# A gated scan with attention over its states: merged score projection, new order of the engines' instructions

**Profiler page.** One profiled execution on the slowest core, in us unless ns is written; L12 is line 12 of the kernel. 1 busy time (PEld: TensorE's weight loads), 2 busy tenths in 40 slices (PEclk: granted clock), 3 DMA queues, 4 the chain that ended last, 5 costly groups with the idle time before them and its releaser, 6 DMA issues.

```text
span 82.5 us, 2896 instructions
## 1 busy us (share of the span) xinstructions
PE 75.7 (92%) x1017; PEld 69.0 (84%) x1017; DVE 57.8 (70%) x272; ACT 55.9 (68%) x220; POOL 33.3 (40%) x81
## 2 busy tenths in 40 slices
PE   6999999999999999999999999999999489999900
PEld 2376789999999999899999999999899379899800
DVE  0363878888788788887888788878888969643500
ACT  4152669898989989899899898998981412222310
POOL 6800445554564465544654556446520022500000
PEclk9999999999999999999999999999999999999995
DMA  0579601115215215211511111111111200049894
GB/s 14 157 207 287 158 5 32 44 35 169 54 32 153 58 43 131 74 45 57 147 35 48 51 40 36 41 48 46 32 47 35 53 8 0 8 127 269 236 258 135
DMA packets 11583, 7.12 MB, mean 86 GB/s; under 512 B 1185, under 2 KB 10658, under 8 KB 11570
## 3 DMA queue, kind: packets, MB, share of 16 engines
q1 hardware_dynamic: 11330, 6.76, 29.3%
q0 software_dynamic: 96, 0.07, 0.5%
q10 hardware_dynamic: 144, 0.13, 0.5%
HBM read 2.76 MB, written 2.10 MB: 59 GB/s over the span
## 4 chain that ended last, share of the span: by engine, by line
PE 87%; ACT 3%; DVE 3%; issue 2%; DVEq 0%; ACTq 0%
PE bank L546 29%; PE bank L534 18%; PE bank L657 9%; PE bank L515 9%; PE bank L644 5%; PE bank L494 5%; PE bank L508 4%; PE bank L636 4%; PE bank L525 2%; DVE bank L378 1%; PE bank L521 1%; ACT hT L273 1%; DVE gz L373 1%; DVE leak_h L368 1%; ACT bank L268 1%
## 5 line engine op out<-in xcount | busy, mean ns | idle before, releaser
L242 POOL TENSOR_TENSOR x1T<-zT,hT 128x128 f32<-128x128 f32 x31 | 14.2, 457 | 26.7 <-ACT hT L273 26.7
L534 PE MATMUL bank<-hT,WhT 128*128 128x64 f32 x124 | 24.3, 278 | 0.4 <-ACT hT L273 0.2
L373 DVE SCALAR_TENSOR_TENSOR gz<-bank,zT 128x64 f32<-128x64 f32 x64 | 14.3, 224 | 10.2 <-ACT bank L268 9.1
L534 PEld LDWEIGHTS bank<-hT,WhT 128*128 128x128 f32 x124 | 18.5, 189 | 1.8 <-ACT hT L273 1.4
L268 ACT ACTIVATE bank<-bank 128x64 f32<-128x64 f32 x64 | 13.7, 215 | 4.1 <-PE bank L534 2.9
L368 DVE TENSOR_TENSOR leak_h<-hT,leak_tile 128x64 f32<-128x64 f32 x62 | 16.2, 262 | 0.0
L273 ACT ACTIVATE hT<-bank 128x64 f32<-128x64 f32 x64 | 14.3, 223 | 2.6 <-DVE bank L378 0.5
L378 DVE TENSOR_TENSOR bank<-leak_h,gz 128x64 f32<-128x64 f32 x64 | 14.9, 233 | 1.1
L279 ACT ACTIVATE q_all<-bank,cols 128x128 f32<-128x128 f32 x32 | 15.0, 480 | 0.0
L237 POOL COPY x_by_group<-x1T 128x128 f32<-128x128 f32 x32 | 13.4, 419 | 3.0 <-DVE x1T L413 1.0
L286 ACT ACTIVATE k_all<-bank,cols 128x128 f32<-128x128 f32 x29 | 14.0, 484 | 0.2
(11 more groups left out here) (78 smaller groups left out, 86.3 us busy)
## 6 DMA issues: line engine op xcount, KB each, us to landing
v_rows<-v_nat SPq DMA_DIRECT2D x32, 64.0 KB
x_nat<-in_x_dram SPq DMA_DIRECT2D x7, 256.0 KB, 3.2
out_dram<-x_nat SPq DMA_DIRECT2D x7, 256.0 KB, 3.0
x_nat<-in_x_dram SPq DMA_DIRECT2D x2, 128.0 KB, 2.8
out_dram<-x_nat SPq DMA_DIRECT2D x2, 128.0 KB, 2.9
W_sb<-in_L_cond_W_dram ACTq DMA_DIRECT2D x1, 128.0 KB, 2.9
wv_sb<-in_L_cond_Wv_dram SPq DMA_DIRECT2D x1, 128.0 KB, 3.1
wq_sb<-in_L_cond_Wq_dram SPq DMA_DIRECT2D x2, 64.0 KB, 3.1
```

The source lines that it names most:

```text
L242: pool.tensor_tensor(x1T[:, t, :], zT[:, t, :], hT[:, t, :], ALU.add).then_inc(x1_ready, 1)
L373: dve.scalar_tensor_tensor(out=half(gz, c), in0=ps_th[c], scalar=1.0, in1=half(zT[:, t, :], c), op0=ALU.add, op1=ALU.mult).then_inc(gz_rea ...
L534: pe.matmul(of_step(ps_u[c], t), WhT[:, :], half(last, c), start=False, stop=True, skip_group_check=True).then_inc(u_ready[c], 1)
```

**Starting point.**

| | before |
|---|---|
| median of 3 runs | 84.21 us |
| profiled execution, own time | 84.31 us |
| its span | 82.5 us |
| granted clock of TensorE, mean | 0.988 |
| TensorE busy | 75.7 us (92%), 1017 instructions |
| VectorE busy | 57.8 us (70%), 272 |
| ScalarE busy | 55.9 us (68%), 220 |
| GpSimd busy | 33.3 us (40%), 81 |
| DMA | 7.12 MB, mean 86 GB/s |

**Reference program.**

```python
def scan(h_t, z, W, b, alpha):           # h_t [128,128], z = x
    Wh, Wz = W[:, :D], W[:, D:]
    def step(h, z_t):
        gate = sigmoid(h @ Wh.T + z_t @ Wz.T + b)
        h_new = tanh(h * (1 - alpha) + gate * z_t)
        return h_new, h_new
    ...
def attention(X1, X2, ...):              # per batch, 32 x 32 scores
    X1e = broadcast X1 over the 32 steps
    Q1 = X1e @ Wq1 + bq1;  K1 = X1e @ Wk1 + bk1
    Q2 = X2 @ Wq2 + bq2;   K2 = X2 @ Wk2 + bk2
    V = concat([X1e, X2]) @ Wv + bv
    A = softmax(Q2 K2^T * s) - alpha * softmax(Q1 K1^T * s)
    return A @ V
x = x + scan(cond, x, W, b, alpha)
x = x + attention(cond, x, ...)
```

**Change tried.** The score is (x1 Wq + bq)(x1 Wk + bk)^T. The change builds M = Wq Wk^T, the column Wk bq, the row term Wq bk and the constant bk.bq once, in the first steps of the scan. q becomes x1 M + Wk bq, and the scores take x1 itself in k's place. The row term rides as a 129th column of v's projection, is transposed once after the scan, and goes into the softmax's offset: top = max + row, offset = row - top. k's projections and evictions are gone. q is projected for two steps at once, three steps back, and v three steps back. The small softmax moves from after the scan to steps 8 to 15. The engines' instructions within a step are reordered, and so are the first residuals, outputs and their copies. Three filler matmuls of 512 columns stand after the scan.

```diff
-    LAG = 2
+    Q_LAG = 3
+    V_LAG = 3
+    A1_STEP = 8
-    OUT_BY_ACT = (0, 2, 4, 6, 8)
+    OUT_BY_ACT = (0, 1, 2, 3, 5, 7)
-        wv_sb = sb("wv_sb", [D, 2, D])
+        wqkT = sb("wqkT", [D, 2 * D + 2])
+        qk_sb = sb("qk_sb", [D, D + 3])
+        wv_sb = sb("wv_sb", [D, 2 * D + 1])
-        k_all = sb("k_all", [D, G, GI, T])
-        v_nat = sb("v_nat", [B, T, D])
+        v_nat = sb("v_nat", [B, T, D + ROW_PAD])
...
# GpSimd, ahead of its steps
+            pool.wait_ge(ld_cols, 3 * DMA)
+            pool.tensor_copy(bk_wide[:, :], bk2_col.broadcast_to([D, B])).then_inc(bk_made, 1)
...
# ScalarE, the steps
             for t in range(T):
-                if t >= 1:
-                    state(t - 1, 1)
                 gate(t, 0)
-                if t >= LAG + 1:
-                    keep_k(t - LAG - 1)
+                if t % PAIR == 0 and t >= PAIR and t + PAIR < T:
+                    z_copy(t + PAIR)
+                if t == 3:
+                    act.wait_ge(qk_done, 1)
+                    act.activation(qk_sb[:, :], ps_qk[:, 0:D + 3], ACT.Copy).then_inc(qk_ready, 1)
+                    act.wait_ge(qk_ready, 1)
+                if t % PAIR == 1 and t >= Q_LAG + 2:
+                    keep_q(t - Q_LAG - 1)
                 gate(t, 1)
                 state(t, 0)
-                if t >= LAG + 1:
-                    keep_q(t - LAG - 1)
-                if t % PAIR == 0 and t + PAIR < T:
-                    z_copy(t + PAIR)
-            state(T - 1, 1)
+                if t == 0:
+                    z_copy(PAIR)
+                if t == 1:
+                    act.wait_ge(wqk_turned, 2)
+                    act.activation(wqkT[:, 0:2 * D], ps_wqk, ACT.Copy).then_inc(wqk_ready, 1)
+                if t == 4:
+                    keep_q(0)
+                if t % PAIR == 1 and t >= Q_LAG + 2:
+                    keep_q(t - Q_LAG)
...
+                state(t, 1)
+            keep_q(T - 3)
             keep_q(T - 2)
             keep_q(T - 1)
...
-            for c in range(NCH):
+            for c in range(NCH - 1):
                 exp(c)
-            for n in range(len(OUT_PARTS)):
-                if n in OUT_BY_ACT:
-                    keep_out(n)
+            keep_out(0)
+            exp(NCH - 1)
+            for n in OUT_BY_ACT[1:]:
+                keep_out(n)
...
# VectorE: scan() and leak() stay; v with its 129th column; after the scan
-            keep_k(T - LAG - 1)
+            for t in range(T - V_LAG, T - 1):
+                keep_v(t)
             for c in range(CH):
                 dve.wait_ge(h_ready[c], T)
             dve.tensor_tensor(x1T[:, T - 1, :], ...)
...
             keep_v(T - 1)
+            dve.wait_ge(v_kept, T)
+            dve.transpose(row_term[:, :], v_nat[:, :, D]).then_inc(row_ready, 1)
...
+            def offset(c):
+                dve.wait_ge(max_ready, c + 1)
+                dve.wait_ge(row_ready, 3)
+                dve.tensor_tensor(rows(s_top, c), rows(s_max, c), rows(row_term, c), ALU.add).then_inc(top_ready, 1)
+                dve.wait_ge(top_ready, c + 1)
+                dve.tensor_tensor(rows(s_off, c), rows(row_term, c), rows(s_top, c), ALU.subtract
+                                  ).then_inc(off_ready, 1)
             def shift(c):
-                dve.wait_ge(max_ready, c + 1)
-                dve.tensor_tensor(rows(s_dif, c), scores(c), over_keys(s_max, c), ALU.subtract).then_inc(dif_ready, 1)
+                dve.wait_ge(off_ready, c + 1)
+                dve.tensor_tensor(rows(s_dif, c), scores(c), over_keys(s_off, c), ALU.add).then_inc(dif_ready, 1)
...
# TensorE
-                if t == 0:
-                    pe.matmul(ps_u[c], b_row[:, :], ones[0:1, :], start=False, stop=False, skip_group_check=True)
-                else:
-                    pe.matmul(ps_u[c], b_parts[:, :], ones3[:, :], start=False, stop=False, skip_group_check=True)
+                pe.matmul(ps_u[c], b_parts[:, :], ones3[:, :], start=False, stop=False, skip_group_check=True)
...
+            def project_q(t, steps, ps):
+                x1_of(t + steps - 1)
+                if 1 <= t < T - 1:
+                    pe.wait_ge(q_kept, t)
+                pe.matmul(ps, qk_sb[:, 0:D], x1T[:, t:t + steps, :], start=True, stop=True).then_inc(q_done, steps)
...
             for t in range(T):
+                gate_of_h(t, 0)
+                if t % PAIR == 0:
+                    gate_of_x(t, 1)
+                elif t + PAIR + 1 < T:
+                    turn_x(t + PAIR + 1)
+                if t == 1:
+                    pe.wait_ge(ld_proj, 2 * DMA)
+                    pe.transpose(ps_wqk[:, 0:D], wq2_sb[:, :], ident[:, :]).then_inc(wqk_turned, 1)
+                    pe.transpose(ps_wqk[:, D:2 * D], wk2_sb[:, :], ident[:, :]).then_inc(wqk_turned, 1)
                 gate_of_h(t, 1)
...
+                if t % PAIR == 1 and t + 1 < T:
+                    gate_of_x(t + 1, 0)
...
+                if t == 2:
+                    pe.matmul(ps_qk[:, M_MAT:M_MAT + D + 1], wqkT[:, WQ:WQ + D], wqkT[:, WK:WK + D + 1],
+                              start=True, stop=True)
+                    pe.matmul(ps_qk[:, M_BIAS:M_BIAS + 1], wqkT[:, WK:WK + D], bq2_col, start=True, stop=True)
+                    pe.matmul(ps_qk[:, M_CONST:M_CONST + 1], bk_wide[:, :], bq2_col, start=True, stop=True
+                              ).then_inc(qk_done, 1)
+                if t == 3:
+                    pe.wait_ge(qk_ready, 1)
+                    project_q(0, 1, ps_q_first)
+                if t % PAIR == 0 and t >= Q_LAG + 1:
+                    project_q(t - Q_LAG, PAIR, ps_q)
+                if t >= V_LAG:
+                    project_v(t - V_LAG)
...
+            project_v(T - 3)
+            project_q(T - 3, PAIR, ps_q)
             project_v(T - 2)
+            keep_warm(WARM_TAIL, bank[2])
+            project_q(T - 1, 1, ps_q_last)
+            project_v(T - 1)
...
             pe.wait_ge(q_kept, T)
-            pe.wait_ge(k_kept, T)
+            pe.wait_ge(x1_kept, T)
             scores(0)
+            residual(0)
             pe.wait_ge(v_kept, T)
+            residual(1)
             scores(1)
-            pe.wait_ge(x1_kept, T)
-            residual(0)
+            residual(2)
             scores(2)
-            residual(1)
+            residual(3)
             scores(3)
-            residual(2)
-            pe.wait_ge(w_ready, 1)
-            residual(3)
-            for n in range(4, 7):
+            outputs(0)
+            outputs(1)
+            for n in range(4, 8):
                 pe.wait_ge(dif_ready, n - 3)
                 residual(n)
-            outputs(0)
-            pe.wait_ge(dif_ready, NCH)
-            residual(7)
-            for n in range(1, len(OUT_PARTS)):
-                if n == 4:
-                    pe.wait_ge(o_ready[0], 1)
-                    residual(8)
+                outputs(n - 2)
+            pe.wait_ge(o_ready[0], 1)
+            residual(8)
+            for n in range(6, 9):
                 outputs(n)
```

More of the change, by code:

```diff
@@ L37, in build_gated_scan_then_diff_attention @@
     BANK = 512
+    ROW_PAD = 4
     DMA = 16
@@ L79, in build_gated_scan_then_diff_attention @@
         wk2_sb = sb("wk2_sb", [D, D])
-        wv_sb = sb("wv_sb", [D, 2, D])
+        wqkT = sb("wqkT", [D, 2 * D + 2])
+        qk_sb = sb("qk_sb", [D, D + 3])
+        wv_sb = sb("wv_sb", [D, 2 * D + 1])
         wq1_sb = sb("wq1_sb", [D, D])
         wk1_sb = sb("wk1_sb", [D, D])
-        cols = sb("cols", [D, 7])
-        leak_col, leak2_col, bq1_col, bk1_col, bq2_col, bk2_col, alpha_col = (cols[:, n:n + 1] for n in range(7))
+        cols = sb("cols", [D, 5])
+        leak_col, leak2_col, bq1_col, bk1_col, alpha_col = (cols[:, n:n + 1] for n in range(5))
+        bq2_col, bk2_col = wqkT[:, BQ:BQ + 1], wqkT[:, BK:BK + 1]
         b_row = sb("b_row", [1, D])
@@ L109, in build_gated_scan_then_diff_attention @@
         w_rows = sb("w_rows", [P, G])
+        row_term = sb("row_term", [P, G])
         s_max = sb("s_max", [P, G])
+        s_top = sb("s_top", [P, G])
+        s_off = sb("s_off", [P, G])
         s_sum = sb("s_sum", [P, G])
@@ L123, in build_gated_scan_then_diff_attention @@
         ps_u = [bank[1 + c][:, 0:PAIR * BC] for c in range(CH)]
-        ps_q, ps_k, ps_v = (bank[3 + n][:, 0:B] for n in range(3))
+        ps_q = bank[3][:, 0:PAIR * B]
+        ps_v = bank[5][:, 0:D + 1]
+        ps_wqk, ps_qk = bank[3][:, 0:2 * D], bank[4]
         ps_th = [bank[6 + c][:, 0:BC] for c in range(CH)]
@@ L127, in build_gated_scan_then_diff_attention @@
         ps_w = [bank[n][:, 0:D] for n in (3, 4, 5)]
-        ps_a1 = bank[0]
-        ps_q_next = bank[6][:, 0:B]
-        ps_q_last, ps_k_last, ps_v_last = (bank[n][:, 0:B] for n in (1, 2, 7))
+        ps_a1 = bank[4]
+        ps_q_first, ps_q_last = bank[4][:, 0:B], bank[0][:, 0:B]
+        ps_v_of = {T - 2: bank[4][:, 0:D + 1], T - 1: bank[7][:, 0:D + 1]}
         ps_s = [bank[n] for n in (6, 7, 1, 2)]
```

(169 more changed lines are left out.)

50 lines of the change are left out of this document (16 added, 34 removed).

**Predicted.** The prediction took TensorE, full in the scan and at the end, as the bound, with a half's chain next in the scan. Sum: 84.2 - 3.4 (scan) - 0.3 (softmax, k's evictions) - 0.5 (stores) = 80.0 us, range 78.3 to 82.1.

**Outcome.** Run time went up by 0.82%.

The change made the kernel slightly slower: 84.58 us median of 20 runs (83.81 to 85.09) against 83.86 us of before in the same comparison (20 runs); the ratio is 1.0082, with a 95% interval of 1.0058 to 1.0105. All ratios here are taken from fast executions alone, as now and then one is some per cent longer at a lower granted clock. The span of the profiled execution went from 82.5 to 82.8 us. The forecast was 80.0 us.

What follows compares the result with a forecast made beforehand.

Steps and rivals of the forecast that it cites:

- What a step waits for: In the scan: TensorE, 45.92 of 46.00 us busy, sets the 1.64 us step; a half's own chain, 1.53 us, limits next.
- The scan's term: In the scan: steps fall from 1.64 to about 1.53 us, 31 x 0.11 = 3.4 us gained.
- The first steps: At the scan's start: no term in the sum; only a possible stalled merge of the weights was named.
- the sentence on the other side: In the scan: new order makes one half wait for the other, step stays 1.64 us, 85 us total; slower given 0.05.
- The small softmax in the scan: The small first softmax moves into the scan, where it costs little; with k's last evictions gone, about 0.3 us gained.
- Scan to scores: Between scan and scores: k's last evictions are gone; with the small softmax's move, about 0.3 us gained.
- Scores and outputs: At the end: TensorE full, 8.24 of 8.30 us, same operation counts, so reordering can't shorten its work; no gain.
- The stores: At the end: stores, beginning at 71.91 us before, start earlier and leave less for the last; about 0.5 us gained.

**Why the time rose by 0.8% where a fall of 5% was forecast.**

The main cause: the change shortened the scan's steady steps, but less than forecast, and its new written orders put three new costs on the critical path outside them: about 1.0 us of waiting in step 5, 0.9 us between scan and scores, and 1.6 us in scores and outputs. With the one wait in step 5 left out the kernel took 0.9917 of the time of the kernel before; with the last x1 add ahead of two copies of v and the fillers out 0.9906; with TensorE's old order after the scan 0.9942; against 1.0082 with all three costs in. With all three edits together it took 0.9695 (81.44 us). So taking out the k projection was not the trouble.

The forecast was a fall of 4.2 us and the span rose by 0.3. The scan up to its last tanh gave 1.57 us in place of 3.4, the stretch from there to the scores -0.88 in place of +0.3, scores and outputs -1.59 in place of 0, the stores +0.60 in place of 0.5.

- **What a step waits for (the first step that failed).** The forecast read TensorE's 45.92 busy of 46.00 us as the limit of the step before, at 1.64 us, and a half's own chain of matmul, two tanh and two VectorE operations as the next limit, at 1.53 us. By the trace of the kernel before, that chain was the limit already. Steady steps alternated between 1.52 and 1.78 us before (but for one even step of 1.79), and in both TensorE took up the first half's state matmul 0.30 us after the state tanh began. Of the 0.26 us between an odd and an even step, 0.19 lay between the gate's product and the sum on VectorE, where the leak product took 0.39 us beside GpSimd's add in place of 0.21. This is read from the trace; the kernel before was not run without GpSimd's add. In the kernel after the change, two experiments agree. With q and v out of TensorE, the steps 10 and 11, still at full clock, took 1.72 and 1.55 us, against 1.71 and 1.55 with them in. With GpSimd's add cut to one column, every steady step took 1.52 or 1.53 us.
- **The scan's term (mis-sized).** Forecast was a gain of 3.4 us, 0.11 us in each of 31 steps. From the first state tanh to the last, 31 steps, it was 0.55 us. The 1.53 us had been read from one even step, and even steps did not get shorter; odd ones fell from 1.78 to 1.63 us. Of these 0.15 us, about 0.07 came from a leak product that starts later beside the add (0.32 in place of 0.39 us), and 0.04 from between the matmul and the gate tanh. The mean of steps 11 to 31 went from 1.66 to 1.575 us, a gain of 34.90 - 33.08 = 1.82 us.
- **The first steps (not in the sum, and the largest loss in the scan).** They were only named in the sentence on the other side, as a merge of the weights that stalls. The merge did not stall, though its two transposes took 0.22 us of TensorE's line in step 1, behind an input transpose that waited 0.37 us for the load of x; that step took 2.07 us in place of 1.74. The larger loss was the first paired q, which waited for ScalarE's copy of q of step 0 although that lies in another bank: 2.60 us for step 5. Without that one wait it was 1.64 us and the kernel 1.0 us shorter in span. The first tanh started 0.91 us sooner, which was not in the forecast and hid the loss. Of that, 0.58 us was left at the tanh of step 1, behind that wait for x's load and the merge's transposes.
- **The small softmax in the scan (wrong that it costs little).** Steps 6 to 10 together took 0.26 us more than before. Step 9 took 1.97 us; with q and v out of TensorE, at the same clock, it took 1.62.
- **Scan to scores (wrong sign).** Forecast was a gain of 0.3 us, since k's last copies are gone. It became a loss of 0.88 us: the last x1 add was written behind two copies of v and began 1.45 us after the last tanh, not 0.13. With the add ahead and the fillers out the first score came 2.07 us after the tanh in place of 2.84.
- **Scores and outputs (the mechanism missed, the largest single loss).** The forecast said that reordering can't shorten TensorE's work, and took it as unable to lengthen it. The stage went from 16.11 to 17.70 us. With TensorE's old order in the new kernel it was 16.06 us. TensorE's busy time there, for the same matmuls, was 14.72 us before, 15.86 with the new order, and 14.76 with the old one back: 1.14 of the 1.59 us. A part's residual and outputs took 1.01 + 0.58 us when the residual's 128-wide transposes and the 32-wide output matmuls alternate, and 1.38 in blocks. The new order changes kind 17 times where the old does 10 times, so a change costs about 0.16 us, an estimate from 1.14 / 7, if all of it comes from the changes. TensorE's gaps without a recorded wait, 1.39 us before and 0.48 + 1.17 after, add 0.26, and a wait for the transposed weights on VectorE 0.19. The Trainium skill, on the page "TensorEngine Tiling (Array Packing)", section "Key Properties", says that changing the tiling mode, and not just the tile, drains TensorE; the longer pieces at each alternation agree with that, though no run here isolates a single change of mode.
- **The stores (right).** Forecast was 0.5 us from stores that start earlier. The first left at 70.63 in place of 71.91 us, and from the last output matmul to the end it was 3.56 in place of 4.16 us. It was a fraction of what the order that brought it cost.

**What to carry to other kernels.**

A change to a software pipeline on engines with fixed orders is priced in four parts: the first rounds, the steady ones, the last ones, and the hand-over. Taking the average gain per round times the number of rounds prices only one. For each wait in the first and last round, ask which instruction on the other engine it needs and what stands ahead of that one. Here a wait on a copy out of another bank and an add behind two copies cost together as much as the whole steady gain.

An engine that is busy all the time need not be the one that a round waits for. Look at the link into it: if its next instruction of the chain starts as soon after its input in long rounds as in short rounds, the limit is elsewhere. And reading a chain's length from one round isn't enough where rounds differ by parity: take two in a row.

**What the runs showed of the hardware.**

- VectorE's product of two SBUF tensors (128 x 64 fp32) took 0.21 us alone, 0.39 us when it began 0.14 us into GpSimd's 0.46 us add (odd steps before the change) and 0.32 us when it began 0.22 us into it (odd steps after). In even steps it began 0.33 us into the add and wasn't stretched. In all three cases it ended 0.53 or 0.54 us after the add had begun. The Trainium skill, "SBUF — State Buffer", section "Who interferes with whom", says that a VectorE instruction with two SBUF inputs contends with a GpSimd instruction that reads SBUF. The run with the narrow add agrees: 0.21 or 0.22 us in every step.
- A lighter TensorE ran slower. With the q and v projections out its records still showed it busy for 9.10 of 10.00 us, but the granted clock went from 1.00 to 0.50 and the span to 94.1 us, in one run. So the work that a change takes from TensorE may have been holding its clock; in the kernel after the change it stayed at 1.00.
- In the long rows of small matmuls after the scan each of these kernels shows one or two gaps of 0.4 to 1.4 us on TensorE with no recorded wait, 1.39 us before, 0.48 and 1.17 after, 1.13 with the old order back. What they are was not tried.
